# Grouped attention on one core: POOL adds the two key halves before the softmax sums are formed

### What does this kernel compute?

```python
x = x + _L0_attn_a_ref(_layernorm(x), ...)       # then fp4 ffn, windows, fp4 ffn, hyena, ternary ffn
x = x + _L1_attn_b_ref(_layernorm(x, axis=-1), wq, wk_down, wv_down, wk_up, wv_up, wo)
x = x + _L1_ffn_ref(...)
```

### What does the change do?

`pr` gets 128 more columns per head. For each unit, once its exponentials are written, POOL adds columns 128 to 255 (the last 128 queries on the first keys) and columns 256 to 383 (the same queries on the last keys) and writes the sum behind them. `weigh` then forms the sums of a head with one product: its moving operand is columns 0 to 127 followed by columns 384 to 511, 256 columns in all, in place of one product of 256 and an accumulating one of 128. TensorE waits for POOL (`merged`) between the value products and the sums. The value products are as they were.

```diff
-        pr = sb("pr", [P, 2, UNITS, 2, ROW])
+        pr = sb("pr", [P, 2, UNITS, 2, ROW + P])
...
         @block.gpsimd
+            for n in range(B):
+                for u in range(UNITS):
+                    at = pr[:, n % 2, u]
+                    reach(pool, expd, UNITS * n + u + 1)
+                    pool.tensor_tensor(at[:, :, ROW:ROW + P], at[:, :, P:L], at[:, :, L:ROW],
+                                       ALU.add).then_inc(merged, 1)
...
-                act.activation(pr[:, n % 2, u], Y2, ACT.Exp).then_inc(expd, 1)
+                act.activation(pr[:, n % 2, u, :, 0:ROW], Y2, ACT.Exp).then_inc(expd, 1)
...
                 for mh in range(2):
                     m_cols = slice(0, L) if mh == 0 else slice(L, ROW)
                     for r in range(4):
                         pe.matmul(yl_bank[...], kv[...], pr[:, n % 2, units[r], r % 2, m_cols], ...)
-                    for r in range(4):
-                        last = pe.matmul(sums[32 * r:32 * r + 32, t * L + mh * P:(t + 1) * L],
-                                         core.col("ones")[:, 0:32], pr[:, n % 2, units[r], r % 2, m_cols],
-                                         start=(mh == 0), stop=(mh == 1), skip_group_check=True)
+                reach(pe, merged, UNITS * n + 2 * t + 2)
+                for r in range(4):
+                    at = pr[:, n % 2, units[r], r % 2, 0:P]
+                    both = bass.AP(at.tensor, at.offset, [list(at.ap[0]), [ROW, 2], [1, P]])
+                    last = pe.matmul(sums[32 * r:32 * r + 32, t * L:(t + 1) * L], core.col("ones")[:, 0:32], both,
+                                     start=True, stop=True, skip_group_check=True)
                 last.then_inc(av_ps, 1)
```

More of the change, by code:

```diff
@@ L1679, in gqa @@
             sem(n) for n in ("normed", "xT_ps", "xT_sb", "q_ps", "q_sb", "kv_ps", "kv_sb"))
-        s_ps, maxed, high, stacked, shift_ps, shift_sb, st_ps, expd = (
-            sem(n) for n in ("s_ps", "maxed", "high", "stacked", "shift_ps", "shift_sb", "st_ps", "expd"))
+        s_ps, maxed, high, stacked, shift_ps, shift_sb, st_ps, expd, merged = (
+            sem(n) for n in ("s_ps", "maxed", "high", "stacked", "shift_ps", "shift_sb", "st_ps", "expd", "merged"))
         av_ps, yl_sb, inverted, scaled, y_ps, added = (
```

### Where does the old version spend its time?

One profiled execution on the slowest core, in us unless ns is written; L12 is line 12 of the kernel. 1 busy time (PEld: TensorE's weight loads), 2 busy tenths in 40 slices (PEclk: granted clock), 3 DMA queues, 4 the chain that ended last, 5 costly groups with the idle time before them and its releaser, 6 DMA issues. The chain is left out here.

```text
span 2136.3 us, 44672 instructions
## 1 busy us (share of the span) xinstructions
PE 1718.8 (80%) x17073; PEld 1178.9 (55%) x17073; DVE 1481.6 (69%) x3124; ACT 1059.9 (50%) x1831; POOL 163.3 (8%) x247
## 2 busy tenths in 40 slices
PE   3899996666666888856666589987987999999798
PEld 2444443544543566635555445545764777777566
DVE  7455554899994888858999833456671778787755
ACT  1788885455544233135555310123762555555387
POOL 2000000000001323300000011351000000000000
PEclk9999997788887899968888789998995999999999
DMA  5000000000000000000000120292000000000011
GB/s 200 2 2 2 2 2 1 0 0 0 0 0 1 1 1 1 1 0 30 30 30 29 35 74 0 83 383 98 0 0 1 3 3 3 3 3 3 2 30 49
DMA packets 60210, 59.12 MB, mean 28 GB/s; under 512 B 1936, under 2 KB 59536, under 8 KB 59664
## 3 DMA queue, kind: packets, MB, share of 16 engines
q1 hardware_dynamic: 60048, 56.82, 7.8%
HBM read 48.03 MB, written 8.78 MB: 27 GB/s over the span
## 5 line engine op out<-in xcount | busy, mean ns | idle before, releaser
L634 ACT ACTIVATE spike_w<-banks 128x1024 f32<-128x1024 f32 x256 | 244.6, 1025 | 44.3 <-PE banks L669 43.3
L942 PE MATMUL banks<-weights,fp_xq 128*128 128x128 f32 x128 | 35.7, 434 | 188.6 <-DVE fp_xq L762 188.6
L1787 ACT ACTIVATE gqa_pr<-banks 128x768 f32<-128x768 f32 x128 | 104.3, 815 | 82.3 <-PE banks L1916 82.2
L683 PE MATMUL banks<-spike_w,spike_vp 128*32 128x256 f32 x2048 | 137.9, 387 | 3.1 <-ACT spike_w L634 1.4
L950 PE MATMUL banks<-wguT,fp_xqT 128*128 128x352 f32 x256 | 127.7, 589 | 7.2 <-DVEq L828 3.8
L1707 DVE TENSOR_REDUCE gqa_nmx<-banks 128x2 f32<-128x256 f32 x128 | 54.1, 423 | 112.7 <-PE banks L1905 109.9
L942 PEld LDWEIGHTS banks<-weights,fp_xq 128*128 128x128 f32 x128 | 22.9, 217 | 196.3 <-DVE fp_xq L762 196.3
L1346 PE MATMUL banks<-taps_w,hyena_xnT 128*128 128x384 f32 x384 | 130.3, 490 | 0.0
L1537 DVE SCALAR_TENSOR_TENSOR ternary_hl<-banks,ternary_hr 128x512 fp32r<-128x512 f32 x128 | 86.1, 691 | 63.2 <-ACT ternary_hr L1576 63.1
L1721 DVE RECIPROCAL gqa_total<-gqa_total 128x128 f32<-128x128 f32 x128 | 119.9, 941 | 1.8 <-ACT gqa_total L1793 1.8
L151 DVE BATCH_NORM_STATS2 st<-x 128x6 f32<-128x128 f32 (+1 forms) x512 | 109.8, 278 | 6.8 <-DMA x<-scratch 3.5
(11 more groups left out here) (263 smaller groups left out, 4394.9 us busy)
## 6 DMA issues: line engine op xcount, KB each, us to landing
hyena_toep<-filters SPq DMA_DIRECT2D x64, 512.0 KB, 7.9
x<-in_x SPq DMA_DIRECT2D x4, 1024.0 KB, 14.7
scratch<-x SPq DMA_DIRECT2D x16, 256.0 KB, 2.1
x<-scratch SPq DMA_DIRECT2D x16, 256.0 KB, 2.8
out<-x SPq DMA_DIRECT2D x16, 256.0 KB, 2.3
raw_weights<-in_wr SPq DMA_DIRECT2D x1, 2400.0 KB, 17.5
weights<-in_wf SPq DMA_DIRECT2D x1, 1351.5 KB, 7.8
raw_weights<-in_wr SPq DMA_DIRECT2D x1, 1187.5 KB, 12.8
```

Source lines behind the costliest of these rows:

```text
L634: act.activation(w[:, u % RING, 2 * half:2 * half + 2, :, :].rearrange("p g m n -> p (g m n)"), banks_of(u, half).rearrange("p a n -> p (a ...
L683: last = pe.matmul(outs[32 * g:32 * g + 32, :], vp[:, s % 2, mh, UNITS * g + j, :], w[:, u % RING, g, mh, :], start=(j == 0 and mh == 0), ...
L1787: act.activation(pr[:, n % 2, u], Y2, ACT.Exp).then_inc(expd, 1)
```

### How fast was the old version?

| | before |
|---|---|
| time, median of 3 | 2135.11 us |
| profiled execution: its own time | 2138.15 us |
| its span | 2136.3 us |
| PE busy (matmul) | 1718.8 us, 80% |
| DVE busy (VectorE) | 1481.6 us, 69% |
| ACT busy (ScalarE) | 1059.9 us, 50% |
| POOL busy (GpSimd) | 163.3 us, 8% |

### What was predicted before the run?

TensorE, busy 49.71 of 50 us in grouped attention, was taken to set the pace; 64 passes losing 0.22 us give 2135.1 - 14.1 = 2121.0 us, with 2121.5 us expected and a range of 2116 to 2130 us.

### Did it help?

New time over old: 0.9938, so faster.

The changed kernel takes 2122.57 us, the median of 4 runs (2121.57 to 2125.04), beside 2135.82 us (2133.69 to 2140.33) for the kernel before, of which there are now four runs as well: a ratio of 0.9938, with a 95% interval of 0.9922 to 0.9954. That is 13.3 us less by the medians, and 9.8 to 16.7 us by the interval. The profiled execution took 2125.04 us, with a span of 2123.3 us.

A forecast was written before the change was run, and what follows sets the result against it.

The forecast's parts named there:

- The addition is hidden: Grouped-attention pass: POOL's addition, 0.641 us in another stage, is done near 1750.5, 1.6 us before the sums at 1752.10.
- The small terms that the prediction left out: TensorE's additional queue wait and the order of groups: perhaps a few hundredths of a us per pass, not summed.
- 0.22 us in each of 64 passes or 14.1 us: Grouped attention: one 128-column group of four products leaves TensorE's stream, two passes for each of 32 samples.
- all of it on the engine that sets the pace: The whole 14.1 us saved falls on TensorE, busy 49.71 of 50 us in grouped attention.
- VectorE has 10 us of every 50 free: In grouped attention VectorE, busy 39.71 of 50 us, can absorb some loss from two engines in SBUF.
- even an addition of twice the length would hide: With 1.6 us left before the sums, a POOL addition twice as long as 0.641 us would still hide.
- strongest way to a slower time: POOL finishes after the sums' turn, or the wait interrupts weight loads: 0.4 us per pass, 25.6 us, 2146.6 us; slower 0.05.
- mention of POOL beside VectorE: Within the slower case: POOL, working beside VectorE, finishes only after the sums' turn; chance of slower 0.05.

### Why was the prediction right, and which of its steps missed?

**The main cause of the gain: TensorE streams one group of 128 columns less in each of 64 passes.** The forecast was 2121.5 us; measured were 2122.57 us (ratio 0.9938). TensorE was busy 49.71 of 50 us in this stage before and 49.69 after, at a granted clock of 1.00, so its stream is the time but for the 2 us told of below. A pass is the value products and sums of four heads, up to the start of the next work; it went from 1.44 to 1.22 us. With the sums put back to two products of 256 and 128 columns, and POOL's addition, the wait and the new order kept, the pass was 1.44 us again and the kernel took 2135.03 us, 0.9997 of the kernel before. With the same 256 columns cut into two products of 128, as many instructions as before the change, the pass stayed at 1.22 us and the kernel took 2123.06 us. It is columns that were saved, not instructions.

**The addition is hidden, as forecast.** It was priced at 0.641 us from another stage and took 0.726 us here, inputs and output in one buffer. It ended 1.46 us ahead of the sums in the median of the passes (forecast 1.6). With the addition and the wait left out, and constants summed in its place, the kernel took 2125.38 us (0.9950), no less than with them. The small terms that the prediction left out, the additional wait and the order of the groups, did not show either: with both kept and two sums products again, the pass was the 1.44 us of the kernel before.

**The size, 0.22 us in each of 64 passes or 14.1 us, was too large by about two us; the step that failed is "all of it on the engine that sets the pace".** From the first pass to the 58th, 57 intervals, the trace shows 10.4 us less, not 57 x 0.22 = 12.5. That the medians differ by 13.3 us is no proof of 14.1: the interval is 9.8 to 16.7 us, and 4.6 us of the 13.0 between the two profiled spans had come about ahead of the stage, in code that is the same. What was given back went to VectorE. It has 0.87 us of batch statistics in every second sample. There its maxima of the scores end later than the shorter TensorE stream needs the PSUM bank that they read, and the time from the second pass of one sample to the first pass of the next stays at about 5.46 us where 5.28 would do (5.50 before). With the statistics left out of the changed kernel, 27 of 28 such intervals were under 5.40 us (16 of 28 with them), and its 57 intervals were 12.7 us shorter than those of the kernel before without its statistics. In that kernel leaving them out was worth nothing (334.39 beside 334.00 us).

**"VectorE has 10 us of every 50 free" was read as room, and it was an average.** VectorE was busy 39.71 of 50 us, and yet in the samples with statistics its work came too late for TensorE. The statement that even an addition of twice the length would hide missed in the same way. It does hide from TensorE's wait for POOL: with each addition made twice the pass stayed at 1.22 us, and the second addition ended 0.66 us ahead of the sums in the median. But the kernel took 2128.48 us (0.9967), and 27 of the 28 intervals into the next sample were over 5.40 us in place of 12. In the sample whose timeline was read, a product on VectorE took 1.14 us in place of 0.69 beside POOL's second addition, and TensorE then waited 0.23 us for VectorE's maxima. The prediction's strongest way to a slower time, 0.4 us lost in each pass to POOL or to the wait for it, was not borne out: none of the first 57 passes was longer than 1.22 us, with the addition made once or twice. Its mention of POOL beside VectorE was real, but with the single addition no such loss shows: the 57 intervals took 323.56 us with it and 324.22 without.

What isn't explained is the end: behind the 58th pass the changed kernel's profile is 2.0 us longer than that of the kernel before (0.7 up to the last pass, 1.3 behind it). From 1995 to 2000 us, just ahead of the last pass, its granted clock was 0.67, a mean of stretches at 2.4 and at 1.2 GHz; in the ten us before, TensorE had been busy 4.98 and then 4.00 of 5 us. The last interval took 4.71 us there, beside 3.61 in the kernel before. The kernel with each addition made twice had such a stretch too (0.71 from 2000 to 2005 us, last interval 4.80 us). Three variants of the changed kernel did not, and their last intervals took 3.39 to 3.40 us: the one without the addition, the one without the statistics, and the one with the same sums in two products. The last two of these make the same additions, so nothing shows that it is the change that brings the lower clock, and no run here tests it.

### What carries over to other kernels?

Where one engine is full and the others have slack, moving an addition from it to an idle engine pays what its stream loses, and the product that is saved is priced by start-to-start times of its group, not by its busy time. But the slack of the next engine is to be read at the moment at which the full one needs it, in the heaviest sample of the pattern: each 0.22 us taken from the full engine leaves the next one that much less time. For a stage that repeats, intervals from pass to pass show 2 us where the medians of a few whole runs, which here spread over 3 to 7 us, can't.

### What did the runs show of the hardware?

- **POOL's addition holds up a cast on VectorE until it is done.** The cast of 128x64 elements to bf16 takes 0.195 us without the additions and 0.715 us in the median with them. In one timeline it starts at 1747.58, 0.04 us behind POOL's addition at 1747.54, and ends at 1748.32, just behind the addition's end at 1748.27. The Trainium skill, SBUF — State Buffer, section "Who interferes with whom", says that casts on VectorE can use the port pair shared with GpSimd, and that whoever is first has it for the whole instruction while the other blocks fully; the trace agrees, with 0.74 us for the cast and 0.73 for the addition:

```profile
1747.54 0.73 POOL L1702 TENSOR_TENSOR gqa_pr<-gqa_pr 128x256 f32<-128x256 f32 x1 [2.12 <-ACT gqa_pr L1793]
1747.58 0.74 DVE L1720 CAST gqa_stack<-gqa_nmx 128x64 bf16<-128x64 f32 x1
```

- **An operation of VectorE with two inputs in SBUF is held up too, one that reads PSUM is not.** With the addition made twice, the subtraction of 128x64 elements went from 0.224 to 0.798 us in the median and the scaling product of 128x512 from 0.69 to 0.81, 1.14 at most; reductions from PSUM stayed at 0.68 us and the reciprocal at 0.94 to 0.95. The same section has that rule for two SBUF inputs against a GpSimd operation that reads SBUF, and the trace agrees. The view by tile of this kernel:

```profile
L1723 DVE CAST gqa_stack<-gqa_nmx x32: 195/568/757, 1633.0 to 1989.4; 128x64 bf16<-128x64 f32 x32
L1725 DVE TENSOR_TENSOR gqa_stack<-gqa_nmx,gqa_stack x32: 224/798/804, 1633.2 to 1990.1; 128x64 bf16<-128x64 f32 x32
```

- **Four fp32 products in four 32-column parts of the array take the time of one.** Four of 256 columns started 0.43 to 0.46 us before the next group; a product of 256 columns over the whole array (the queries, L1848) has its two records 0.216 us apart, which is 0.43 us for one as well. Four of 128 columns took 0.22, and the switch to a product over the whole array added 0.11 to 0.12 us in the timelines of the passes, with one sums product or two.
